# The second feed-forward layer of a decoder layer with the activations as the loaded operand

## The chip, the core and the metric

The kernel runs on one core of a Trainium2 chip. The core has a matrix engine (TensorE, PE in the profile; PEld is its loading of the stationary operand), VectorE (DVE), ScalarE (ACT), GpSimd (POOL) and queues that issue DMAs (SyncE's is SPq, ScalarE's is ACTq). The metric is the device time of one execution in microseconds, as the median of several runs. A matmul here loads one operand of 128 rows by up to 128 columns (the stationary one) and streams the other past it; its result has one row per column of the stationary operand and one column per column of the streamed one, and it lands in PSUM, which VectorE and ScalarE can read and GpSimd isn't asked to.

## The reference

The input is 64 sequences of 64 tokens with 128 features, and a context of the same shape. Three parts follow each other, each added to its input: a gated recurrence over the tokens, a cross attention with gates and a running maximum, and a feed-forward layer with three experts. The last one is what the change touches:

```
xf = layernorm(x)
top1 = argmax(softmax(xf @ gate_w.T))                 # two routed experts
masked = xf[None] * one_hot(top1).T[:, :, None]       # unrouted tokens are zero
h = relu(einsum('end,edh->enh', masked, w1) + b1)     # hidden 512
expert_out = einsum('enh,ehd->end', h, w2) + b2
shared = relu(xf @ sw1 + sb1) @ sw2 + sb2             # an expert for all tokens
x = x + expert_out.sum(axis=0) + shared
```

Every token gets all three output biases, so their sum is one row of 128 numbers.

## The kernel before

All numbers are 32-bit. The tokens are worked in 8 groups of 512 (16 sequences, half of their tokens). The recurrence takes 64 serial steps, each a small matmul (L863), a tanh on ScalarE (L630) and one VectorE instruction (L1141); groups 0 to 3 need the first 32 steps, groups 4 to 7 all of them. For each group the output product of the recurrence follows (L1014, four matmuls of 128 columns with the states as the stationary operand), the attention, and the feed-forward layer.

Of the feed-forward layer of one group: the normalised rows are turned on PE into features by tokens (L784 into the bank `ps_mix`), split into a high and a low part, and the first layer makes 12 blocks of 128 hidden features by 512 tokens, each of three matmuls (L948 to L950) into one of two banks. ScalarE adds the bias, takes the relu and writes `hid` (L715, three buffers). The second layer adds 12 blocks up in one bank, `ps_l2`, with the weights as the stationary operand (L959, one matmul of 512 columns for each block). Its result is features by tokens, so ScalarE evicts it with the sum of the three biases (`y_out`, L721, into `y_t`), PE turns it with four transposes into `ps_mix` (`y_turn`, L784), VectorE adds it to the residual `x2` (`o`, L1216), and SyncE stores four pieces (L463). The first block of the next group waits for the eviction.

`ps_mix` is one bank for seven uses: the output product, the turns and some small products; each waits for the reader of the one before. `fill` are matmuls on PE that compute nothing that is used (L975).

The order of the work is written out by hand in `PLAN`: each operation has a slot for each of its uses, and each engine goes through the slots from 0 up and issues what stands there; within an engine the order is that of the slots, and semaphores guard the data. The feed-forward layer's first matmul has slot 427. `table` loads the set of ScalarE's functions that has both the exponential and the logarithm ahead of their use; where it isn't there, the program gets loads where the next function needs them.

```
mix_ops = ("out_product", "y_turn", "e1_turn", "q_turn", "gates", "a_cols", "x3_turn")
```

GpSimd does, among other things, the states' subtraction (L505), the roots of the variances (L482 and L484), the mask of the attention's decay (L585), the sum of the input and the recurrence's output bias (L494) and the difference of the expert inputs (`e0`, L570).

Of the kernel before, what the change touches and what calls it, by code (L numbers as in the profile page):

```python
# [5 lines left out]
ALU = mybir.AluOpType  # L6
# [5 lines left out]
P = 128  # L12
# [19 lines left out]
    "load_chunk": (None, None, 8, 38, 61, 109, 162, 227),  # L32
    "prep_stats0": (None, 13, 21, 52, 80, 142, 199, 281),
    "prep_stats1": (None, 16, 23, 55, 87, 172, 201, 284),
    "prep_aggr": (None, 19, 32, 58, 101, 180, 241, 308),
    "prep_rstd": (None, 22, 35, 62, 104, 189, 248, 322),
    "prep_norm0": (None, 27, 42, 74, 124, 210, 264, 341),
    "prep_norm1": (None, 30, 46, 94, 150, 215, 265, 370),
    "prep_turn": (None, 33, 57, 103, 158, 224, 272, 373),
    "prep_xt": (None, 37, 66, 108, 166, 226, 275, 378),  # L40
    "prep_inp0": (None, 44, 70, 134, 175, 230, 330, 385),
    "prep_inp1": (None, 47, 72, 137, 178, 240, 333, 389),
    "prep_inp_out": (None, 49, 78, 143, 185, 249, 335, 411),
    "prep_gate0": (None, 50, 82, 148, 197, 257, 376, 416),
    "prep_gate1": (None, 53, 86, 152, 202, 261, 381, 418),
    "prep_gate_out": (None, 56, 92, 156, 208, 282, 386, 420),
# [3 lines left out]
    "base_a": (None, 68, 118, 169, 235, 323, 405, 540),  # L50
    "residual_base": (128, 133, 329, 437, 651, 671, 763, 843),
    "out_product": (225, 292, 426, 536, 658, 751, 841, 925),
# [7 lines left out]
    "q_turn": (256, 338, 461, 580, 694, 780, 877, 965),  # L60
    "q_out": (259, 339, 466, 584, 697, 783, 880, 970),
    "q_heads0": (286, 343, 477, 622, 725, 821, 907, 979),
    "q_heads1": (289, 344, 504, 624, 728, 824, 910, 1016),
    "gates": (263, 346, 470, 587, 699, 787, 882, 977),
    "softplus": (268, 356, 474, 590, 702, 791, 886, 982),
    "scans": (270, 363, 483, 596, 714, 797, 892, 989),
    "bounce": (279, 369, 489, 602, 718, 803, 898, 993),
    "a_cols": (306, 371, 502, 627, 727, 808, 913, 1002),
    "a_cols_out": (309, 375, 518, 636, 735, 812, 916, 1004),
    "mask": (312, 383, 520, 638, 738, 815, 918, 1005),  # L70
    "arg": (318, 417, 534, 650, 750, 839, 926, 1020),
    "qk": (307, 360, 532, 645, 754, 834, 920, 1028),
    "decay_exp": (325, 423, 543, 657, 753, 842, 930, 1027),
# [3 lines left out]
    "h_n": (347, 465, 581, 695, 781, 865, 950, 1044),  # L77
    "h_square": (351, 468, 585, 698, 785, 878, 958, 1046),
# [85 lines left out]
def decoder_layer(nc, x, ctx_in, w_a, w_b, w_in, b_in, w_gate, b_gate, w_out, b_out,  # L164
# [3 lines left out]
    with ExitStack() as stack:  # L168
# [423 lines left out]
        def _(act):  # L592
# [85 lines left out]
            for n in range(SLOTS):  # L678
# [28 lines left out]
                for m in at("relu", n):  # L707
# [5 lines left out]
                    if m == 0:  # L713
                        act.wait_ge(b2_ready, 1)
# [678 lines left out]
```

## Time and profile before

| | |
|---|---|
| time, median of 3 runs | 323.65 us (323.44 to 326.69) |
| the profiled execution | 324.29 us, its span 322.5 us |
| granted clock of TensorE over the span | 0.991 |
| PE busy | 302.7 us, 94% |
| DVE busy | 213.5 us, 66% |
| ACT busy | 161.8 us, 50% |
| POOL busy | 110.5 us, 34% |

The span goes from the first to the last instruction of one profiled execution; the execution's own time is 1.8 us longer. Busy is the time in which an engine had an instruction. Matmuls are pipelined: a single one shows longer than its share of a stream, so the price of one in a stream is read from the starts of neighbours or from the chain of waits, which counts only what each step adds.

### The profile page before, as it was taken

What the parts mean: (1) busy time and instruction counts of PE and PEld (TensorE: products, weight loads), DVE (VectorE), ACT (ScalarE), POOL (GpSimd) and SP (SyncE); (2) the same over time, 40 slices, a digit from 0 to 9 for tenths busy, and PEclk for the clock granted to TensorE, in tenths of its full rate; (3) what the DMA queues carried; (4) which work ended last, traced back from release to release, by engine and by line L of the source; (5) the groups of instructions that cost most, each with busy time, mean ns of one, the idle gap of its engine ahead of it and who ended that gap; (6) DMA issues with size and microseconds to landing.
All of it is one profiled execution on the core that took longest, in us unless ns stands there. A gap on an engine that the chain in (4) does not pass through costs nothing.

```text
span 322.5 us, 6479 instructions
## 1 busy us (share of the span) xinstructions
PE 302.7 (94%) x2247; PEld 218.3 (68%) x2247; DVE 213.5 (66%) x677; ACT 161.8 (50%) x346; POOL 110.5 (34%) x137
## 2 busy tenths in 40 slices
PE   1989999999899999999999999999999999999993
PEld 1768886887788766776766576667666665666651
DVE  2255454586878879688788978888769794454001
ACT  2445554464475474466466344544644454454540
POOL 3832536508033604331653345154341312310300
PEclk9999999999799999999999999999999999999998
DMA  4733210612012004102021200040020003100002
GB/s 120 240 106 101 77 55 2 163 36 68 2 49 53 0 4 99 32 3 61 7 74 28 67 0 3 13 120 14 21 68 0 0 4 98 36 0 2 0 0 65
DMA packets 24001, 15.24 MB, mean 47 GB/s; under 512 B 2569, under 2 KB 21538, under 8 KB 23970
## 3 DMA queue, kind: packets, MB, share of 16 engines
q1 hardware_dynamic: 23394, 14.58, 17.0%
q8 instruction: 18, 0.29, 0.4%
q10 hardware_dynamic: 576, 0.26, 0.3%
q14 instruction: 13, 0.11, 0.1%
HBM read 12.67 MB, written 2.16 MB: 46 GB/s over the span
## 4 chain that ended last, share of the span: by engine, by line
PE 80%; DVE 8%; issue 3%; ACT 3%; POOL 1%; SPq 1%; DMA 1%; DVEq 0%; POOLq 0%; ACTq 0%
PE ps_l L959 24%; PE ps_l L948 7%; PE ps_l L950 6%; PE ps_l L949 6%; PE ps_att L1066 5%; PE ps_pre L863 4%; PE ps_mix L784 4%; PE ps_mix L975 4%; DVE q_nat L1115 3%; PE ps_att L1078 2%; PE ps_mix L1042 2%; PE ps_l L815 2%; PE ps_mix L1014 2%; PE ps_pre L854 2%; PE ps_l L828 2%
## 5 line engine op out<-in xcount | busy, mean ns | idle before, releaser
L959 PE MATMUL ps_l<-hid,w_sb 128*128 128x512 f32 x192 | 93.0, 595 | 0.0
L715 ACT ACTIVATE hid<-ps_l,bias_cols 128x512 f32<-128x512 f32 x96 | 65.3, 687 | 55.1 <-PE ps_l L950 46.9
L948 PE MATMUL ps_l<-x_hi,w_hi 128*128 128x512 f32 x96 | 53.9, 561 | 0.0
L959 PEld LDWEIGHTS ps_l<-hid,w_sb 128*128 128x128 f32 x192 | 34.5, 189 | 20.5 <-issue 14.1
L950 PE MATMUL ps_l<-x_hi,w_lo 128*128 128x512 f32 x96 | 37.8, 394 | 0.0
L949 PE MATMUL ps_l<-x_lo,w_hi 128*128 128x512 f32 x96 | 37.6, 392 | 0.0
L630 ACT ACTIVATE ps_pre<-ps_pre 128x64 f32<-128x64 f32 x62 | 13.0, 209 | 37.8 <-PE ps_pre L863 37.8
L1141 DVE SCALAR_TENSOR_TENSOR neg_tg<-neg_tg,ps_pre 128x64 f32<-128x64 f32 x62 | 13.4, 216 | 26.6 <-ACT ps_pre L630 26.3
L863 PEld LDWEIGHTS ps_pre<-neg_tg,a_neg 128*128 128x128 f32 x122 | 21.2, 193 | 10.8 <-DVE neg_tg L1141 6.2
L505 POOL TENSOR_TENSOR s_t<-c,neg_tg 128x384 f32<-128x384 f32 (+1 forms) x16 | 17.8, 1120 | 31.3 <-PE ps_mix L1014 22.5
L585 POOL TENSOR_TENSOR decay<-causal,a_cols 128x1024 f32<-128x1024 f32 x8 | 15.4, 1924 | 36.1 <-ACT a_cols L758 36.1
L948 PEld LDWEIGHTS ps_l<-x_hi,w_hi 128*128 128x128 f32 x96 | 18.1, 189 | 10.4 <-issue 7.4
L863 PE MATMUL ps_pre<-neg_tg,a_neg 128*128 128x64 f32 x122 | 22.5, 267 | 2.2 <-DVE neg_tg L1141 1.5
L949 PEld LDWEIGHTS ps_l<-x_lo,w_hi 128*128 128x128 f32 x96 | 18.2, 190 | 9.1 <-issue 7.7
L482 POOL TENSOR_SCALAR var_g<-mv_g 128x4 f32<-128x4 f32 x16 | 3.7, 231 | 59.3 <-DVE mv_g L1110 58.8
L570 POOL TENSOR_TENSOR x_hi<-x_hi 128x512 fp32r<-128x512 f32 x8 | 10.3, 1292 | 33.3 <-DVE x_lo L1230 33.3
L950 PEld LDWEIGHTS ps_l<-x_hi,w_lo 128*128 128x128 f32 x96 | 18.0, 188 | 4.2
L1296 DVE SCALAR_TENSOR_TENSOR c_diag<-ps_att,decay 64x1024 f32<-64x1024 f32 x16 | 19.5, 1218 | 2.1 <-PE ps_att L1066 1.9
L1216 DVE TENSOR_TENSOR x<-ps_mix,x 128x512 f32<-128x512 f32 x8 | 5.5, 686 | 21.2 <-PE ps_mix L784 21.2
L975 PE MATMUL ps_mix<-w_nat,ident 128*128 128x256 f32 x62 | 18.4, 397 | 1.0 <-DVE g_i L1251 0.8
L484 POOL TENSOR_TENSOR rstd_g<-var_g,minus_half 128x4 f32<-128x4 f32 x16 | 18.1, 1132 | 1.3
L1078 PEld LDWEIGHTS ps_att<-v_ones,c_diag 128*64 128x64 f32 x512 | 15.6, 138 | 4.3 <-DVE c_diag L1296 3.4
(186 smaller groups left out, 580.0 us busy)
## 6 DMA issues: line engine op xcount, KB each, us to landing
arg<-row_scratch SPq DMA_DIRECT2D x16, 256.0 KB, 4.0
ctx_nat<-in_ctx SPq DMA_DIRECT2D x8, 256.0 KB, 3.7
x_g<-in_x SPq DMA_DIRECT2D x32, 64.0 KB, 2.2
out_x<-x SPq DMA_DIRECT2D x32, 64.0 KB, 1.8
x_tb<-in_x SPq DMA_DIRECT2D x14, 128.0 KB, 2.9
w_sb<-in_L_ffn_w SPq DMA_DIRECT2D x1, 512.0 KB, 6.2
w_nat<-in_L_ffn_w SPq DMA_DIRECT2D x1, 512.0 KB, 7.4
row_scratch<-nm_rows SPq DMA_DIRECT2D x32, 2.0 KB
```

The lines of the kernel that those rows point to most:

```text
L484: pool.tensor_tensor(dst, ve, minus_half[:, 0:width], ALU.pow).then_inc(signal, 1)
L505: pool.tensor_tensor(s_t[:, :, lo:hi], c2[:, t0 + lo + 1:t0 + hi + 1, b0:b0 + GB].rearrange("p t b -> p b t"), w2n[:, t0 + lo:t0 + hi, b0: ...
L715: act.activation(hid[:, m % 3, :], ps_l1[k % 2][:], ACT.Relu, bias=bias_cols[:, k:k + 1]).then_inc(hid_ready, 1)
L863: pe.matmul(pre_at(t), a_neg[:], w2n[:, t - 1, :], start=False, stop=True, skip_group_check=True).then_inc(pre_ready, 1)
L948: pe.matmul(ps_l1[k % 2][:], w1_hi[:, e, col:col + P], x3_hi[:, e, :], start=True, stop=False)
L949: pe.matmul(ps_l1[k % 2][:], w1_hi[:, e, col:col + P], x3_lo[:, e, :], start=False, stop=False)
L950: pe.matmul(ps_l1[k % 2][:], w1_lo[:, e, col:col + P], x3_hi[:, e, :], start=False, stop=True).then_inc(l1_done, 1)
L959: pe.matmul(ps_l2[:], w2_sb[:, k, :], hid[:, n % 3, :], start=(k == 0), stop=(k == NK - 1)).then_inc(l2_done, 1)
L975: pe.matmul(ps_mix[:, 0:2 * P], ident[:], w_nat[:, 0:2, :].rearrange("p n d -> p (n d)"), start=True, stop=True)
L1066: last = pe.matmul(ps_att[S * j:S * j + S, r // 2, m * P:(m + 1) * P], ctx_t[:, b0 + b, :], q_heads[:, b].rearrange("p h s -> p (h s)"), s ...
L1078: last = pe.matmul(ps_att[S * b:S * b + S, m // 2, col:col + DH + 1], c_diag[:, R * b + NH * m + h].rearrange("p j s -> p (j s)"), v_ones[ ...
L1296: last = dve.scalar_tensor_tensor(c_diag[r, :, j, :], ps_att[r].rearrange("p a (c s) -> p (a c) s", s=SH), DH ** -0.5, decay[r], ALU.mult, ...
```

## The change

The second layer swaps its operands: for each block, four matmuls each load 128 tokens of `hid` (hidden features by tokens) and stream the 128x128 weights of the block. The result lands in `ps_l2` as tokens by features. The eviction `y_out`, the turn `y_turn` and the buffer `y_t` are removed. `o` on VectorE reads `ps_l2` itself and adds it to `x2`; the first block of the next group waits for `o`. The biases are now rows: two DMAs bring them to all partitions, GpSimd adds them up once (`b2`) and adds the sum to `x2` for each group (`x2_base`), after `x2` has been normalised and before `o`. Of the last group's store, SyncE issues two of the four pieces and ScalarE two. All slots of `PLAN` are new, with 27 fillers where there were 31, and the loads at the start stand in another order. The lines of the table that the text names, and the code:

```diff
 PLAN = {
...
-    "softplus": (268, 356, 474, 590, 702, 791, 886, 982),
...
-    "h_rstd": (362, 487, 600, 706, 801, 885, 968, 1053),
...
-    "y_out": (560, 665, 752, 850, 945, 1019, 1091, 1130),
-    "y_turn": (597, 670, 759, 855, 946, 1023, 1125, 1132),
-    "o": (610, 677, 764, 861, 948, 1026, 1127, 1133),
-    "store": (676, 686, 822, 863, 1008, 1029, 1128, 1134),
...
-    "table": (267, 583, 691, 692),
...
+    "softplus": (269, 348, 475, 589, 691, 794, 882, 967),
...
+    "h_rstd": (361, 482, 588, 694, 781, 873, 961, 1042),
...
+    "o": (579, 678, 771, 859, 947, 1024, 1080, 1121),
+    "store": (583, 680, 776, 911, 949, 1027, 1083, 1124),
...
+    "b2": (390,),
...
+    "table": (268, 655, 778, 1094),
...
+    "x2_base": (541, 546, 744, 747, 831, 988, 1059, 1066),
 }
...
-        mix_ops = ("out_product", "y_turn", "e1_turn", "q_turn", "gates", "a_cols", "x3_turn")
+        mix_ops = ("out_product", "e1_turn", "q_turn", "gates", "a_cols", "x3_turn")
...
+        def store_lanes(eng, g, r):
+            b0, s0 = first_batch(g), SH * half(g)
+            dst = out[b0 + r:b0 + GB:BPT, s0:s0 + SH, :].rearrange("k s d -> s k d")
+            eng.dma_start(dst, x2[SH * r:SH * r + SH, g % 3]).then_inc(stored[g % 3], 16)
...
             def load_rows(k):
+                if k == 3:
+                    sp.dma_start(b2_rows[:, 0:2, :], b2.partition_broadcast(P)).then_inc(rows_loaded[3], 16)
+                    sp.dma_start(b2_rows[:, 2, :], sb2.partition_broadcast(P)).then_inc(rows_loaded[3], 16)
+                    return
...
+                    for r in range(BPT if g < NG - 1 else BPT // 2):
+                        store_lanes(sp, g, r)
...
+                for _ in at("b2", n):
+                    pool.wait_ge(rows_loaded[3], 32)
+                    then(pool.tensor_tensor(b2_rows[:, 0, :], b2_rows[:, 0, :], b2_rows[:, 1, :], ALU.add))
+                    settle()
+                    pool.tensor_tensor(b2_rows[:, 0, :], b2_rows[:, 0, :], b2_rows[:, 2, :], ALU.add).then_inc(b2_ready, 1)
+                for g in at("x2_base", n):
+
+                    pool.wait_ge(x3_ready, g + 1)
+                    pool.wait_ge(b2_ready, 1)
+                    pool.tensor_tensor(x2[:, g % 3], x2[:, g % 3], b2_rows[:, 0, :].unsqueeze(1).to_broadcast([P, NTL, D]),
+                                       ALU.add).then_inc(x2_based, 1)
...
-                for g in at("y_out", n):
-
-                    act.wait_ge(l2_done, NK * (g + 1))
-                    if g >= 1:
-                        act.wait_ge(y_done, g)
-                    act.activation(y_t[:], ps_l2[:], ACT.Identity, bias=b2_sum[:]).then_inc(y_t_ready, 1)
...
+            act.wait_ge(o_ready, NG)
+            for r in range(BPT // 2, BPT):
+                store_lanes(act, NG - 1, r)
...
                 if k == 0 and g >= 1:
-                    pe.wait_ge(y_t_ready, g)
+                    pe.wait_ge(o_ready, g)
...
-                pe.matmul(ps_l2[:], w2_sb[:, k, :], hid[:, n % 3, :], start=(k == 0), stop=(k == NK - 1)).then_inc(l2_done, 1)
+                for m in range(NTL):
+                    last = pe.matmul(ps_l2[:, m * P:(m + 1) * P], hid[:, n % 3, m * P:(m + 1) * P], w2_sb[:, k, :],
+                                     start=(k == 0 and m == 0), stop=(k == NK - 1), skip_group_check=True)
+                last.then_inc(l2_done, 1)
...
-                for g in at("y_turn", n):
-                    mix_free("y_turn", g)
-                    pe.wait_ge(y_t_ready, g + 1)
-                    transposes(ps_mix, y_t[:].rearrange("p (k m) -> p k m", k=NTL)).then_inc(y_done, 1)
...
-                    dve.wait_ge(y_done, g + 1)
-                    dve.tensor_tensor(x2[:, g % 3], ps_mix[:].rearrange("p (k m) -> p k m", k=NTL), x2[:, g % 3],
+                    dve.wait_ge(l2_done, NK * (g + 1))
+                    dve.wait_ge(x2_based, g + 1)
+                    dve.tensor_tensor(x2[:, g % 3], ps_l2[:].rearrange("p (k m) -> p k m", k=NTL), x2[:, g % 3],
                                       ALU.add).then_inc(o_ready, 1)
```

In the new table ScalarE's relus around slot 590 stand at 577, 593, 596, 603 and 609, its tanhs at 584 and 607, and PE's second-layer blocks at 587, 591, 595 and 601, with first-layer products at 581, 599 and 604. The bias rows are loaded at slot 105.

## Rows read from the trace of the kernel before

**Rows 1.** The page, part 1: busy time, share of the span, instructions.
```profile
PE 302.7 (94%) x2247; PEld 218.3 (68%) x2247; DVE 213.5 (66%) x677; ACT 161.8 (50%) x346; POOL 110.5 (34%) x137
```
**Rows 2.** Busy time of each engine in two stretches.
```profile
20.00:106.90 86.90, 82.07 (x642) 69.31 (x643) 58.16 (x230) 44.91 (x113) 36.15 (x40) 0.98 0.21 56
106.90:316.70 209.80, 207.19 (x1550) 138.65 (x1548) 148.72 (x419) 108.36 (x205) 64.09 (x60) 1.00 0.12 29
```
**Rows 3.** The same view, the fillers of L975 alone (PE, PEld).
```profile
20.00:106.90 86.90, 16.75 (x56) 9.16 (x56) 0.98 0.21 56
```
**Rows 4.** All waits of PE, 106.9 to 316.7: in total, times, longest.
```profile
PE ps_mix L784 <- DVE q_nat L1115: 2.6, 5, 0.7
```
**Rows 5.** The chain that ended last, its end: start, duration, what.
```profile
313.44 0.23 PE ps_l L950
313.67 1.72 PE ps_l L959 x4
315.39 0.44 PE ps_mix L784 x4
315.83 0.88 PE ps_l L959 x2
...
316.72 0.70 ACT y_t L721
...
318.22 0.69 DVE x L1216
```
**Rows 6.** Timeline of PE around 162 and 243 us: start, duration, what.
```profile
162.45 1.05 PE L1014 MATMUL ps_mix<-w_out_t,s_t 128*128 128x128 f32 x8
163.34 0.59 PE L959 MATMUL ps_l<-hid,w_sb 128*128 128x512 f32 x1
...
242.51 1.16 PE L1014 MATMUL ps_mix<-w_out_t,s_t 128*128 128x128 f32 x8
...
243.75 0.40 PE L949 MATMUL ps_l<-x_lo,w_hi 128*128 128x512 f32 x1
```
**Rows 7.** Timeline of PE's weight loads around 162 us.
```profile
161.60 0.19 PEld L959 LDWEIGHTS ps_l<-hid,w_sb 128*128 128x128 f32 x1 [0.24 <-issue]
...
162.46 0.86 PEld L1014 LDWEIGHTS ps_mix<-w_out_t,s_t 128*128 128x128 f32 x7 [0.24 <-issue]
```
**Rows 8.** The chain that ended last, around 92 us: one filler.
```profile
92.19 0.49 PE ps_mix L975 x2
```
**Rows 9.** The store's issues, L463: duration ns min/median/max, first and last start.
```profile
L463 SPq DMA_DIRECT2D out_x<-x x32: 315/444/1884, 166.1 to 320.3; - x32
```
**Rows 10.** Groups of ScalarE: table loads by line; busy us, mean ns, idle before.
```profile
L630 ACT ACT_TABLE_LOAD x2 | 2.6, 1283 | 0.0
L751 ACT ACT_TABLE_LOAD x2 | 2.6, 1283 | 0.0
L776 ACT ACT_TABLE_LOAD x2 | 2.6, 1283 | 0.0
```
**Rows 11.** Timeline of ScalarE around 88 us.
```profile
88.09 1.28 ACT L751 ACT_TABLE_LOAD   x1
89.38 0.31 ACT L751 ACTIVATE ln_f<-abs_f 128x128 f32<-128x128 f32 x1
```
**Rows 12.** GpSimd's instructions of L494: duration ns min/median/max.
```profile
L494 POOL TENSOR_TENSOR x_g<-x_g,b_out_rows x8: 1264/1286/2268, 39.4 to 214.5; 128x512 f32<-128x512 f32 x8
```
**Rows 13.** Timeline of GpSimd around 159 us.
```profile
158.97 2.27 POOL L494 TENSOR_TENSOR x_g<-x_g,b_out_rows 128x512 f32<-128x512 f32 x1
```
**Rows 14.** Timeline of VectorE around 160 us: two products of the router.
```profile
160.01 1.37 DVE L1362 CUSTOM_DVE_ANT_0 x_e<-x,route_diff 128x128 f32<-128x128 f32 x1
...
161.32 0.28 DVE L1362 CUSTOM_DVE_ANT_0 x_e<-x,route_diff 128x128 f32<-128x128 f32 x1
```
**Rows 15.** Timeline of PE: the first FFN matmul.
```profile
102.98 0.48 PE L948 MATMUL ps_l<-x_hi,w_hi 128*128 128x512 f32 x1
```
**Rows 16.** VectorE's sum: its waits over the span, in total, times, longest.
```profile
DVE x L1216 <- PE ps_mix L784: 21.2, 5, 17.0
```

More of the change, by code:

```diff
@@ new lines @@
+    "softplus": (269, 348, 475, 589, 691, 794, 882, 967),
+    "scans": (272, 361, 483, 602, 698, 799, 889, 971),
+    "bounce": (278, 367, 490, 606, 702, 805, 895, 975),
+    "a_cols": (286, 372, 492, 620, 706, 812, 900, 982),
+    "a_cols_out": (290, 375, 496, 625, 708, 814, 903, 986),
+    "mask": (294, 378, 499, 628, 711, 816, 906, 992),
+    "arg": (327, 423, 526, 648, 733, 833, 922, 1003),
+    "qk": (323, 391, 508, 623, 707, 818, 920, 999),
+    "decay_exp": (333, 428, 533, 656, 738, 838, 925, 1007),
[3 rows of a table added]
@@ new lines @@
+    "h_n": (353, 467, 569, 681, 759, 861, 950, 1029),
+    "h_square": (355, 470, 573, 685, 761, 866, 952, 1034),
+    "h_var": (357, 478, 575, 689, 774, 869, 959, 1038),
+    "h_rstd": (361, 482, 588, 694, 781, 873, 961, 1042),
+    "h_y": (376, 491, 597, 705, 785, 876, 964, 1044),
[7 rows of a table added]
+    "route": (411, 518, 644, 727, 823, 914, 1001, 1075),
[10 rows of a table added]
+    "relu": (434, 443, 458, 484, 487, 493, 500, 510, 520, 530, 537, 551, 560, 571, 577, 593, 596, 603, 609, 619,
[10 rows of a table added]
+    "store": (583, 680, 776, 911, 949, 1027, 1083, 1124),
@@ new lines @@
+    "ctx_evac": (38, 75, 113, 179, 221, 284, 319, 387),
+    "rest_turn": (32,),
+    "rest_out": (102,),
+    "load_small": (8,),
+    "load_group": (7, 66, 310, 325, 590, 629, 720, 786),
+    "load_rows": (9, 4, 2, 105),
+    "load_w1": (0, 3),
+    "load_w2": (120, 62),
+    "fill": (399, 364, 352, 16, 275, 251, 356, 213, 381, 368, 170, 148, 409, 238, 407, 273, 362, 486, 384, 22, 19,
+        12, 359, 354, 143, 296, 208),
+    "v_mm": (42, 81, 119, 183, 241, 288, 331, 404),
+    "v_out": (46, 86, 133, 191, 257, 297, 336, 418),
@@ L200, in decoder_layer @@
         half_neg_bgate = sb("half_neg_bgate", [P, 1])
-        b2_sum = sb("b2_sum", [P, 1])
-        b2_part = sb("b2_part", [P, 1])
+        b2_rows = sb("b2_rows", [P, 3, D])
         a_pos = sb("a_pos", [P, P])
@@ L280, in decoder_layer @@
         hid = sb("hid", [P, 3, TOK])
-        y_t = sb("y_t", [P, TOK])
         io_loaded, ab_loaded, w_loaded = sem("io_loaded"), sem("ab_loaded"), sem("w_loaded")
-        rows_loaded = [sem(f"rows_loaded{n}") for n in range(3)]
+        rows_loaded = [sem(f"rows_loaded{n}") for n in range(4)]
         w1_loaded, w2_loaded = [sem(f"w1_loaded{n}") for n in range(2)], [sem(f"w2_loaded{n}") for n in range(2)]
@@ L459, in _ @@
                     sp.wait_ge(o_ready, g + 1)
-                    b0, s0 = first_batch(g), SH * half(g)
-                    for r in range(BPT):
-                        dst = out[b0 + r:b0 + GB:BPT, s0:s0 + SH, :].rearrange("k s d -> s k d")
-                        sp.dma_start(dst, x2[SH * r:SH * r + SH, g % 3]).then_inc(stored[g % 3], 16)
+                    for r in range(BPT if g < NG - 1 else BPT // 2):
+                        store_lanes(sp, g, r)
             for n in range(3):
@@ L698, in _ @@
                                    ACT.Copy).then_inc(rest_copied, 1)
-                for _ in at("b2", n):
-                    act.wait_ge(rest_copied, 3)
-                    then(act.activation(b2_part[:], bias_cols[:, NK:NK + 1], ACT.Identity, bias=bias_cols[:, NK + 1:NK + 2]))
-                    settle()
-                    act.activation(b2_sum[:], b2_part[:], ACT.Identity, bias=bias_cols[:, NK + 2:NK + 3]).then_inc(b2_ready, 1)
                 for j in at("w_hi", n):
```

129 lines of the change are left out of this document (50 added, 79 removed), and 78 rows, old and new, of the table PLAN.

## The prediction

> **What bounds the kernel now.** The page's first part comes first: the matrix engine (PE) is busy 94% of the span, VectorE 66%, ScalarE 50%, GpSimd 34% [rows 1]. The end of a busy matmul is modelled, so next come the stretches and the engine's waits. Up to 106.9 us PE has 82.07 us of work in 86.9, and fillers, which compute nothing, are 16.75 us of it [rows 2, 3]: there the recurrence and the first group's chain set the pace. From 106.9 to 316.7 us PE is busy 207.19 of 209.80 us, and its only waits, five for the normalised queries, are 2.6 us together [rows 2, 4]. That stretch is bound by PE's own work: a microsecond of matmul removed there is a microsecond off the end, one added is one on. The chain of waits at the end shows a second, short stage: the last matmul of the second layer, ScalarE's eviction, the turn, VectorE's sum, and then the store [rows 5].
>
> **The second layer, 96 blocks.** A block was one 512-column matmul in two passes; it becomes four matmuls of 128 columns in eight. The trace has the old form back to back: 1.72 us for two, 0.86 a block [rows 5]. It also has the new form, exactly: the output product at L1014 loads 128x128 f32 activations and streams 128 columns of f32 weights, four matmuls, eight records. Between two second-layer matmuls it starts at 162.45 and its follower at 163.34: 0.89 us [rows 6]. The old form's loads take 0.19 us; eight of them end to end would be 1.5 us, but seven of the new form's stand in 0.86 us, beside the passes [rows 7]. So a block costs 0.03 more, and 96 cost +2.9 us. The bounds: 0 if the same columns cost the same time (0.86), and 1.01 us from the slowest L1014: it starts at 242.51 after other matmuls, and the second pass after it starts at 243.75, less 0.23 for the first [rows 5, 6]: +0.15 a block, or +14 us. I take 0.89, since its neighbours are those that the new blocks have.
>
> The row of the loads bears on a rule of the Trainium skill. TensorE: Matmul & The Clock Gate, Part 3, The mechanism, says that weight loads overlap a running matmul only where the row groups differ, and here all 128 rows are used by both. By that, six more loads a block would show in full. The row with seven loads inside 0.86 us disagrees, and it decides.
>
> **The turn goes.** Four transposes take 0.44 us of PE in the chain, at 315.39 [rows 5]. Seven of the eight lie in the bound stretch: -3.1 us. The eighth is counted in the tail. Of the fillers placed after the first FFN matmul the order before had two, the order after has one: -0.5 us, by the 0.49 that one takes in the chain [rows 8]. The three fewer before it save nothing: that stretch waits for the recurrence.
>
> **The tail.** Before, the last matmul ends at 316.71 and the sum starts at 318.22 [rows 5]; after, the sum reads the bank of the second layer at once: -1.5 us. The store's four issues take 0.444 us each on SyncE's queue, and the last begins at 320.3 [rows 9]. Two queues with two issues each bring the last issue forward by 2 x 0.444: -0.9 us, or 0 if ScalarE's queue starts late. Nothing is queued behind ScalarE's wait there: it is its last act.
>
> **ScalarE.** Eight evictions of 0.70 us are removed [rows 5]. ScalarE is busy 108 of 209.8 us in the bound stretch [rows 2], so I give nothing for them. But the order changes the table loads. Where no preload stands ahead, a logarithm and the exponential after it draw one load each; with a preload there is one, and one back at the next tanh [rows 10]. Before, the variance root of group 2 and the softplus of group 3 shared the preload at slot 583: two loads. After, they stand at 588 and 589 with no preload (the next is at 655): a load for the logarithm, one for the exponential, one for the next logarithm, one back at the tanh in 607: four. That is 2 x 1.283 = 2.6 us more [rows 10] of ScalarE in a place where the relus at 593, 596 and 603 wait behind it in order, and PE waits for their output. PE has two blocks and one first-layer product to do meanwhile. Bounds 0 and 2.6, taken 1.3, between, as the cover is about half.
>
> Of the price of a load: a load of 1.28 us from 88.09, and the next activation at 89.38, 0.01 after it [rows 11]. The Trainium skill, ScalarE: Activation LUTs, What ACT_TABLE_LOAD costs, adds a drain of 1.38 us to each switch; the sum by it would be 2.8 us higher. The rows show no such gap.
>
> **GpSimd and VectorE.** The bias rows are added to the residual on GpSimd, eight times, with the form of L494: 1.286 us at the median [rows 12], 10 us in all. GpSimd is busy 64 of 209.8 us [rows 2]; behind its wait for the normalised rows stand the first-expert difference, the decay mask and the roots of the next groups. The same kind of sum holds up VectorE: while L494 ran from 158.97 to 161.24, the first product of the router took 1.37 us against 0.28 for the second [rows 13, 14]. The cover is VectorE's idle time, 61 us of the bound stretch [rows 2]; without it, 1.1 us a hit, up to 8.7. VectorE's sum itself is unchanged, 0.69 [rows 5]. I take 0 for this edit. The two broadcast loads of the biases on SyncE stand ahead of four loads of the context, half of the second layer's weights and two chunks of input; they are issued at slot 105, and two issues at 0.444 us [rows 9] delay loads whose readers come 60 slots and more later: 0. The two small bias sums on ScalarE: 0.
>
> **A new wait.** The first block of a group now waits for VectorE's sum of the group before, where it waited for ScalarE's eviction. Both take 0.7 us [rows 5]. In the new order PE has other work between the two blocks at each of the seven borders; the least, from group 2 to 3 and from 6 to 7, is two products of the first layer, three passes of 0.23 each, and a turn of 0.44 [rows 5]: 1.8 us. Queued behind the sum on VectorE are the next group's normalisation and rest; PE, behind its wait, holds everything. Taken as 0; the price is in the rivals.
>
> **The order as a whole** is new. What PE does before the first FFN matmul is the same but for about 1 us; that stretch ends at 102.98 [rows 15]. Its length hangs on the recurrence and on one group's chain, with 4.8 us of idle and 16.75 of fillers as the room on one side [rows 2, 3]; I take 0, and 3 us either way.
>
> **Sum.** +2.9 - 3.1 - 0.5 - 1.5 - 0.9 + 1.3 = -1.8 us. The profiled execution took 324.29 us, 1.8 of it outside the span of 322.5, so it becomes 322.5; it lay 0.64 above the median of the three runs, 323.65, so the median becomes 321.8. The runs spread over 1% themselves, so under 1%, or 3.2 us, is no change that can be told. Its own range is 318.5 to 325.
>
> **Rivals.** (1) The new order shortens the first stretch. For: everything after is bound by PE's work, so a gain there passes whole to the end, and one filler of 0.49 us in the chain is not needed work [rows 8]. Against: the recurrence has the same steps. 3 us more: 318.8. Chance 0.22.
> (2) Slower: VectorE becomes the gate at the borders. Place: the seven borders between groups, where PE's next block waits for the sum. For: VectorE is busy 148.7 of the 209.8 us [rows 2], works in order, and is held up by GpSimd, which gets more. Against: its sum stood waiting for the turn before, 21.2 us in five places, 17.0 of them in one at the end [rows 16], so it was early and not late. The sum without it is -1.8, so above 0.3 us a border the kernel gets slower; above 0.7 by more than 1%. With 1 us at each of seven: 328.8. Chance 0.12.
> (3) The eight short passes cost more between first-layer products. With 0.95, halfway between 0.89 and 1.01, 96 blocks give 5.8 us more: 327.6; no gain is left from 0.91. Chance 0.09.
> (4) Loads don't hide. Six more of 0.19 [rows 7] on 96 blocks: 109 us more, 431. Against it stands the row of the loads [rows 7]. Chance 0.01.
> (5) The change doesn't do what it says: the eviction is not gone but has moved into the sum, and what was removed was no bound. Then only the block's price stays: 323.65 + 2.9 = 326.5. Against: the turns are PE work in a bound stretch. Chance 0.04.
>
> **How the numbers follow.** The forecast has 0.52; about 0.12 of it lies under 320.4. Faster by over 1%: 0.12 + 0.21 = 0.33. Slower by over 1% (above 326.9): 0.08 from (2), 0.06 from (3), 0.01 from (4), 0.03 from the forecast's and (5)'s upper ends: 0.18. The rest is 0.49. The range takes in (1) with 2 us more and the lower part of (2) and (3): 316.8 to 327.5.
>
> **What would show it.** The second layer's records go from 192 to 768; from the first pass of a block to its follower 0.89, or 0.95 or more for (3). The turn of y_t and its eviction are gone; at the end the sum follows the last matmul within 0.1 us, and two queues issue the store. ScalarE has two table loads more, at its lines of the logarithm and the exponential. PE's waits in the bound stretch name the sum in VectorE for (2), and a relu if my table step was too small. The first FFN matmul starts within 3 us of 102.98, or I am wrong about the order. The prediction fails most easily on what it takes as 0: the order, and VectorE.

## The result and the profile after

The changed kernel takes 326.39 us, median of 12 runs (324.81 to 329.34), against 323.65 of 12 runs of the kernel before: ratio 1.0087 [1.0061, 1.0112]. It is 0.9% slower; the forecast was 321.8. The profiled execution took 326.32 us, its span 324.5 (before: 324.29 and 322.5), 2.0 more; that of the kernel before lay 0.64 above its median. Ratios, here and below, compare the fast runs, with a 95% interval in brackets; one run of `both_mends`, of 328.17 us, is slow and counts in its median only.

The page, part 1, of the changed kernel; it answers to [rows 1]:

```profile
PE 300.1 (92%) x2783; PEld 263.0 (81%) x2783; DVE 216.9 (67%) x677; ACT 160.8 (50%) x340; POOL 120.2 (37%) x147
```

Busy time of each engine up to the first matmul of the feed-forward layer and from there to the last one (start and end, length, then PE, PEld, DVE, ACT, POOL, the clock); it answers to [rows 2], with cuts at this kernel's own places:

```profile
20.00:104.80 84.80, 75.76 (x617) 63.52 (x616) 57.35 (x218) 42.29 (x110) 32.89 (x38) 1.00 0.25 66
104.80:320.80 216.00, 211.87 (x2115) 189.73 (x2114) 153.04 (x431) 111.29 (x205) 77.11 (x71) 1.00 0.12 30
```

All waits of PE in the second of these stretches (in total, times, longest); they answer to [rows 4]:

```profile
PE ps_mix L1022 <- DVE x_lo L1232: 1.7, 1, 1.7
PE ps_l L953 <- ACT hid L723: 1.4, 1, 1.4
PE ps_l L965 <- ACT hid L723: 0.7, 1, 0.7
PE ps_mix L789 <- DVE q_nat L1119: 0.3, 1, 0.3
```

The end of the chain that ended last; it answers to [rows 5]:

```profile
313.37 1.79 PE ps_l L965 x16
...
318.14 2.69 PE ps_l L965 x24
320.83 0.02 issue
320.85 0.69 DVE x L1221
```

The last store, timelines of SyncE's and ScalarE's queues; they answer to [rows 9]:

```profile
321.57 0.79 SPq L368 DMA_DIRECT2D out_x<-x  x2
...
321.58 0.86 ACTq L368 DMA_DIRECT2D out_x<-x  x2
```

And the first matmul of the feed-forward layer on PE's timeline, which answers to [rows 15]:

```profile
104.86 0.48 PE L953 MATMUL ps_l<-x_hi,w_hi 128*128 128x512 f32 x1
```

Much stands there as it was forecast: 1.79 for two blocks and 2.69 for three, so 0.895 and 0.897 a block; no turn of `y_t`; the sum 0.02 us after the last matmul; two issues on each queue. Yet the first matmul comes 1.9 us later than before, and the stretch from it to the last matmul's end is 320.83 - 104.86 = 215.97 long, against 316.71 - 102.98 = 213.73. What follows the last matmul went from 322.5 - 316.71 = 5.8 to 324.5 - 320.83 = 3.7. So +1.9 + 2.2 - 2.1 = +2.0, the whole difference of the spans.

From the starts of neighbours on PE's timeline, the second stretch divides as follows (us of PE that each kind of work takes for itself; `both_mends` and `all_mends` are experiments, below):

| | before | changed | split | both_mends | all_mends |
|---|---|---|---|---|---|
| both layers' matmuls | 154.9 | 158.5 | 158.4 | 158.3 | 158.6 |
| turn of `y_t` | 2.9 | 0 | 2.9 | 0 | 0 |
| fillers | 0.55 | 0.65 | 0.54 | 0.65 | 0.65 |
| all other PE work | 52.9 | 52.8 | 52.9 | 52.5 | 52.8 |
| PE waits | 2.6 | 4.0 | 2.4 | 0.9 | 0.9 |
| the stretch | 213.7 | 216.0 | 217.0 | 212.3 | 212.9 |

### The profile page after: what moved, and what is told of

It is laid out like the page before. It is cut to its first block and busy times, and to the rows that moved or that the text cites. A ratio compares the mean times of both kernels' runs of the same rounds, so it can differ in the third digit from the quotient of the medians.

```text
span 324.5 us, 7557 instructions
## 1 busy us (share of the span) xinstructions
PE 300.1 (92%) x2783; PEld 263.0 (81%) x2783; DVE 216.9 (67%) x677; ACT 160.8 (50%) x340; POOL 120.2 (37%) x147
## 5 line engine op out<-in xcount | busy, mean ns | idle before, releaser
L965 PEld LDWEIGHTS ps_l<-w_sb,hid 128*128 128x128 f32 x768 | 94.0, 192 | 5.3 <-ACT hid L723 1.3
L965 PE MATMUL ps_l<-w_sb,hid 128*128 128x128 f32 x768 | 96.8, 276 | 0.7 <-ACT hid L723 0.7
L953 PE MATMUL ps_l<-x_hi,w_hi 128*128 128x512 f32 x96 | 43.8, 456 | 1.4 <-ACT hid L723 1.4
L868 PEld LDWEIGHTS ps_pre<-neg_tg,a_neg 128*128 128x128 f32 x122 | 20.5, 192 | 9.4 <-DVE neg_tg L1145 7.3
L953 PEld LDWEIGHTS ps_l<-x_hi,w_hi 128*128 128x128 f32 x96 | 18.2, 190 | 4.5 <-ACT hid L723 1.7
L1221 DVE TENSOR_TENSOR x<-ps_l,x 128x512 f32<-128x512 f32 x8 | 5.5, 685 | 18.7 <-PE ps_l L965 18.7
L1119 DVE TENSOR_SCALAR x<-x,mv_g,rstd_g 128x128 f32<-128x128 f32 x32 | 13.0, 469 | 7.3 <-POOL rstd_g L488 7.2
L983 PE MATMUL ps_mix<-w_nat,ident 128*128 128x256 f32 x54 | 15.6, 395 | 2.2 <-DVE g_i L1256 1.5
L488 POOL TENSOR_TENSOR rstd_g<-var_g,minus_half 128x4 f32<-128x4 f32 x16 | 17.0, 1065 | 1.3
```

The source lines that it names most:

```text
L488: pool.tensor_tensor(dst, ve, minus_half[:, 0:width], ALU.pow).then_inc(signal, 1)
L868: pe.matmul(pre_at(t), a_neg[:], w2n[:, t - 1, :], start=False, stop=True, skip_group_check=True).then_inc(pre_ready, 1)
L953: pe.matmul(ps_l1[k % 2][:], w1_hi[:, e, col:col + P], x3_hi[:, e, :], start=True, stop=False)
L965: last = pe.matmul(ps_l2[:, m * P:(m + 1) * P], hid[:, n % 3, m * P:(m + 1) * P], w2_sb[:, k, :], start=(k == 0 and m == 0), stop=(k == NK ...
L983: pe.matmul(ps_mix[:, 0:2 * P], ident[:], w_nat[:, 0:2, :].rearrange("p n d -> p (n d)"), start=True, stop=True)
```

## Where PE waits, and behind what

ScalarE's timeline around the second wait of the list (144 to 151 us):

```profile
144.73 1.28 ACT L776 ACT_TABLE_LOAD   x1
146.03 0.22 ACT L776 ACTIVATE h_ln<-h_var 128x16 f32<-128x16 f32 x1
146.26 1.28 ACT L778 ACT_TABLE_LOAD   x1
147.56 0.22 ACT L778 ACTIVATE h_rstd<-h_ln 128x16 f32<-128x16 f32 x1
...
148.39 1.28 ACT L753 ACT_TABLE_LOAD   x1
149.68 0.31 ACT L753 ACTIVATE ln_f<-abs_f 128x128 f32<-128x128 f32 x1
149.90 1.25 ACT L723 ACTIVATE hid<-ps_l,bias_cols 128x512 f32<-128x512 f32 x2
```

This is the place that the prediction named: three loads for a logarithm, an exponential and a logarithm, with the relu behind them. PE's first-layer matmul starts at 150.62, after 1.36 us without work.

GpSimd's timeline before the longest wait, then VectorE's and PE's:

```profile
186.95 1.33 POOL L498 TENSOR_TENSOR x_g<-x_g,b_out_rows 128x512 f32<-128x512 f32 x1 [1.62 <-DMA x_g<-in_x]
188.24 2.99 POOL L601 TENSOR_TENSOR x<-x,b_rows 128x512 f32<-128x512 f32 x2
```

```profile
187.19 1.12 DVE L1371 TENSOR_SCALAR pick<-route 128x4 f32<-128x4 f32 x1
188.34 1.75 DVE L1373 TENSOR_TENSOR x_e<-x,pick 128x512 f32<-128x512 f32 x1
190.01 2.30 DVE L1292 TENSOR_TENSOR decay<-decay,arg 128x1024 f32<-128x1024 f32 x1
192.24 0.68 DVE L1232 TENSOR_TENSOR x_lo<-ps_mix,x_hi 128x512 fp32r<-128x512 f32 x1
```

```profile
192.97 1.16 PE L1022 MATMUL ps_mix<-w_out_t,s_t 128*128 128x128 f32 x8 [1.73 <-DVE x_lo L1232]
```

Three sums stand in a row on GpSimd, the output bias of L498 and two groups' `x2_base`, until 191.2. During them three VectorE instructions take about 1 us more each than they do elsewhere in this trace. Around 102 us GpSimd runs nothing, and the same three take:

```profile
102.26 0.17 DVE L1371 TENSOR_SCALAR pick<-route 128x4 f32<-128x4 f32 x1
102.47 0.69 DVE L1373 TENSOR_TENSOR x_e<-x,pick 128x512 f32<-128x512 f32 x1
...
103.81 1.22 DVE L1292 TENSOR_TENSOR decay<-decay,arg 128x1024 f32<-128x1024 f32 x1
```

The low part of the turned rows is queued behind them on VectorE; until it is read, `ps_mix` is not free, and PE's output product, which takes that bank next, waits 1.73 us with all of PE behind it.

## The experiments

The kernel before was run beside each set and took 323.83, 323.85, 323.99 and 324.20 us. The experiments' tables are written in fewer lines than the changed kernel's, so the same code has line numbers 22 lower in most of them (L931 for L953).

**The smaller matmuls alone** (`split`), in the kernel before; everything else, the eviction and the turn too, stays:

```diff
-                pe.matmul(ps_l2[:], w2_sb[:, k, :], hid[:, n % 3, :], start=(k == 0), stop=(k == NK - 1)).then_inc(l2_done, 1)
+                for m in range(NTL):
+                    last = pe.matmul(ps_l2[:, m * P:(m + 1) * P], w2_sb[:, k, :], hid[:, n % 3, m * P:(m + 1) * P],
+                                     start=(k == 0 and m == 0), stop=(k == NK - 1), skip_group_check=True)
+                last.then_inc(l2_done, 1)
```

> The kernel before in its own order, with each second-layer matmul of 512 columns cut into four of 128 and nothing else: the weights stay the loaded operand, eviction and turn stay. It prices the short passes alone. My theory (a block costs 0.03 to 0.042 us more): 2.9 to 4.0 us more than before, about 327. The rival that the short passes cost more beside first-layer products (0.95 us a block): 8.6 us more, about 332. If the price is nothing: 323.65.

327.56 us, ratio 1.0119 [1.0094, 1.0144]: +3.9. In its chain two blocks take what they take in the changed kernel:

```profile
317.13 1.78 PE ps_l L960 x16
```

The price is that of four matmuls instead of one, whichever operand is loaded. By the table above it is 3.5 us of PE here and 3.6 in the changed kernel, 0.036 to 0.038 a block.

**The whole change in the order of before** (`swap_old_order`). The slots are those of the kernel before; `o` takes the slots of `y_out`, and each bias sum stands one slot behind its group's `e0`:

```diff
-    "o": (579, 678, 771, 859, 947, 1024, 1080, 1121),
+    "o": (560, 665, 752, 850, 945, 1019, 1091, 1130),
...
-    "x2_base": (541, 546, 744, 747, 831, 988, 1059, 1066),
+    "x2_base": (460, 579, 691, 780, 877, 963, 1040, 1095),
```

> The whole change in code, but in the order of the kernel before: the sum stands where the eviction stood, the bias sum right behind each first-expert difference on GpSimd. Theory (the loss lies in the new order, not in the swapped operands): blocks +4.0, turns -2.9, tail -2.1, so 1 us less than before, about 322.7. Rival (the swap itself loses, through the blocks or through waits for VectorE's sum): 326 or more, as the changed kernel.

324.48 us, ratio 1.0017 [1.0000, 1.0035]. Most of the loss belongs to the order; but the change itself, without its order, is no gain either. Of the expected gain of 1.0 its trace has the turns (-2.9) and the tail (-2.1), but against them stand 4.3 for the blocks, 0.4 more of waits for `q_nat` (3.0) and a first matmul 0.5 later: 0.2 more than before, in the two profiled executions.

**The first stretch in the order of before** (`old_start`), in the changed kernel: all slots under 427, among them

```diff
-    "load_chunk": (None, None, 10, 33, 55, 96, 144, 205),
+    "load_chunk": (None, None, 8, 38, 61, 109, 162, 227),
...
-    "prep_turn": (None, 28, 51, 91, 139, 201, 262, 341),
+    "prep_turn": (None, 33, 57, 103, 158, 224, 272, 373),
```

> The changed kernel with the slots before 427, the first feed-forward matmul, taken from the kernel before. Theory (the new order starts the first feed-forward matmul 1.9 us later, and that passes whole to the end): about 1.9 us less than the changed kernel, 324.5. Rival (what is gained at the start is lost again in the bound stretch, where waits take it up): 326.4 as the changed kernel.

326.52 us, ratio 1.0092 [1.0069, 1.0116]: no gain. The trace shows why this does not yet speak for the rival. The two halves were joined so that the matmul of recurrence step 48 came to stand just ahead of the first matmul of the feed-forward layer. PE's timeline of this kernel:

```profile
104.01 0.43 PE L846 MATMUL ps_pre<-neg_tg,a_neg 128*128 128x64 f32 x2 [1.20 <-DVE neg_tg L1123]
104.28 1.11 PE L1000 MATMUL ps_mix<-w_out_t,s_t 128*128 128x128 f32 x8
105.14 0.48 PE L931 MATMUL ps_l<-x_hi,w_hi 128*128 128x512 f32 x1
```

The low part of the layer's input was ready at 102.05, against 101.58 in the kernel before, but PE waited 1.20 us for VectorE with that step, and the layer started at 105.14.

**Without the bias sums** (`no_bias_sum`):

```diff
-                for g in at("x2_base", n):
-
-                    pool.wait_ge(x3_ready, g + 1)
-                    pool.wait_ge(b2_ready, 1)
-                    pool.tensor_tensor(x2[:, g % 3], x2[:, g % 3], b2_rows[:, 0, :].unsqueeze(1).to_broadcast([P, NTL, D]),
-                                       ALU.add).then_inc(x2_based, 1)
...
-                    dve.wait_ge(x2_based, g + 1)
```

> The changed kernel without GpSimd's eight sums of residual and bias row, so the output lacks the second layer's biases. Theory (two of these sums at 188 us hold up VectorE, whose late remainder holds the mixed bank and PE for 1.7 us): 1.7 us less than the changed kernel, 324.7, and the wait of the output product at 193 us gone. Rival (GpSimd's sums are hidden, as I had forecast): the same 326.4.

325.79 us, ratio 1.0050 [1.0026, 1.0073]; 0.6 under the changed kernel, a third of what the theory said. The wait at 193 us is gone from the trace, and the stretch behind the first matmul is 213.8 long, 2.1 less. But in that execution the first matmul came at 106.61. The start of the changed order moves from execution to execution, and it hid the gain; the next section separates the two and says what moves it.

**The table loads** (`preload`), in the changed kernel:

```diff
-    "table": (268, 655, 778, 1094),
+    "table": (268, 588, 655),
```

> The changed kernel with only the placing of the forced loads of ScalarE's table mended: one more ahead of the third head rstd, and the two that only repeat what is loaded already left out, so 10 loads where it had 14. Theory (the three loads from 144.7 to 149.7 us let TensorE wait 1.36 us for the relu that follows): that wait shrinks to under 0.5 us and the time is about 1.0 to 1.4 us below the changed kernel, 325.0 to 325.4. Rival (the wait only moves to the next producer, the group's chain being late anyway): 326.4, and TensorE's idle time in the bound stretch stays at 4.0 us.

326.40 us, ratio 1.0060 [1.0033, 1.0087]. By the median the rival holds. But in the trace the wait at 150 us is gone, and ten loads are left of fourteen; the next section shows why the median does not tell. The two preloads at 778 and 1094 were not replaced by anything: in the changed kernel they had loaded what was there.

**The bias sums moved** (`bias_behind`), each one slot behind its group's `e0`:

```diff
-    "x2_base": (541, 546, 744, 747, 831, 988, 1059, 1066),
+    "x2_base": (461, 565, 678, 773, 859, 947, 1023, 1090),
```

> The changed kernel with its eight bias sums on GpSimd moved right behind the same group's e0 product, so that no two stand back to back; nothing else. Theory (the pair at 188 to 194 us stretches three VectorE operations, and the out product behind them waits 1.73 us): the wait is gone, the time falls by about 1.7, to 324.7. Weaker form, as leaving the sums out gave only 0.6: 325.8. Rival (the sums cost their place wherever they stand, since they hold VectorE for 1.1 us each): 326.4 or above, with new TensorE waits near the new places.

325.06 us, ratio 1.0033 [1.0006, 1.0059]: 1.3 less. The wait at 193 us is gone, and no new one comes. Behind its first matmul this execution takes as long as the one without the sums (219.4 and 219.5 us, next section): spread out, they cost nothing that shows.

**Both edits** (`both_mends`), the two diffs above together.

> Both edits together, the loads and the bias sums, in the changed kernel. Theory, if the two waits add up: 3.1 us below the changed kernel, 323.3, with TensorE idle under 1.5 us in the bound stretch. If they share their slack with the wait for the out product that both delay: 324.5. Rival (the loss lies in the first stretch, up to the first matmul of the FFN): within 1 us of the changed kernel, 325.5 to 326.5.

324.07 us, ratio 0.9995 [0.9968, 1.0021]: 2.3 less. PE's waits behind 104 us in this kernel:

```profile
PE ps_l L943 <- ACT hid L701: 0.7, 1, 0.7
PE ps_mix L767 <- DVE q_nat L1097: 0.2, 1, 0.2
```

**The new first stretch in the old order** (`new_start`): `swap_old_order` with the slots under 427 of the changed kernel, the reverse of the diff of `old_start`.

> The swap in the order of before, which ran in 324.48 us, with only the first stretch (up to the first matmul of the FFN) taken from the changed kernel's order. Theory (the new first stretch brings that matmul 1.9 us later, as the two profiles show): 326.4, with the first matmul of the FFN near 105 us. Rival (its start differs between executions by as much as between the two orders, so the difference of two profiles says nothing, and the loss lies behind it): 324.5, within 0.5.

326.63 us, ratio 1.0093 [1.0056, 1.0130], against 324.48 without it: +2.1. The theory holds for the time. In the profiled execution, the slowest of the seven (329.21), the first matmul came at 107.87 and not near 105; what moved it there is in the next section.

**One load moved** (`chunk_first`), in `both_mends`:

```diff
-    "load_chunk": (None, None, 10, 33, 55, 96, 144, 205),
+    "load_chunk": (None, None, 7, 33, 55, 96, 144, 205),
```

> The kernel with both edits (324.07 us), with one load moved on SyncE's queue: the third chunk of activations, which the new order issues at 16.2 to 18.0 us behind four loads of x_g and the small weights, goes ahead of them; it can be issued from 13.4 us on, when the first chunk's turn frees its buffer. Theory (the new first stretch is late because the eighth step of the recurrence hangs on that load: it is issued at 14.96 us in the kernel before and the step comes at 28.6 us; 29.4 to 32.3 us in the new order): the step comes back to 28.6 or before and the time falls by 1 to 2 us, to 322.0 to 323.0. Rival (the new first stretch loses its time in the order of VectorE's and TensorE's work, with data there in time): 324.1.

324.11 us, ratio 0.9993 [0.9969, 1.0017]; `both_mends` has 324.07. The load was issued at 13.68, 3.3 us earlier than in `both_mends`; the eighth step of the recurrence came at 28.97 instead of 29.67, but the eleventh 4.91 us later in both, where the kernel before needs 3.73. The gain of 1 to 2 us did not come: the load is not what the new first stretch mainly lacks. Whether it gives a part (in the profiled executions the first matmul comes 0.85 earlier) is taken up in the next section.

**All three edits** (`all_mends`): `both_mends` with the first stretch of before, and step 48 where the order of before has it, behind the first matmul of the layer (`step_w` 428, `step_mm` 429, `step_th` 430; in `old_start` all three were 426).

> The kernel with both edits, with the whole first stretch in the order of before and the matmul of step 48 behind the first matmul of the FFN, where the order of before has it. Theory (the first stretch of the new order costs 2.1 us, as the run with that stretch alone gave): 322.0, the first matmul of the FFN at 103.0 to 103.5 us, and faster than the kernel before by about 1.6 us. Rival (the stretch behind is tied to the new start, as the earlier run with the old start was no faster): 324.1.

321.37 us, median of 8 runs (320.80 to 323.00), ratio 0.9913 [0.9885, 0.9941]. This version beats both kernels: 0.9% faster than before, 1.5% faster than the changed one. PE's timeline of it, to be set beside that of `old_start`:

```profile
102.16 1.05 PE L1000 MATMUL ps_mix<-w_out_t,s_t 128*128 128x128 f32 x8
102.97 0.48 PE L931 MATMUL ps_l<-x_hi,w_hi 128*128 128x512 f32 x1
```

**Step 48 put back** (`step48_ahead`): `all_mends` with those three slots at 426 again.

> The kernel with all three edits (321.37 us) with one thing put back as the earlier run with the old start had it: the gate's weighting of step 47 on VectorE and the matmul and tanh of step 48 stand just ahead of the first matmul of the FFN, not just behind it. Theory (that is why the old start alone gained nothing: in its trace TensorE waits 1.2 us there for VectorE, and everything behind it in TensorE's order waits too): the first matmul of the FFN comes 1.5 to 2.2 us later, at 104.5 to 105.2 us, and the time is 322.9 to 323.6. Rival (the place costs nothing that is not won back, and the old start gained nothing because the two waits behind it took the gain): 321.4, within 0.5.

323.06 us, ratio 0.9978 [0.9956, 1.0000]: 1.7 more than `all_mends`, as the theory said. In the profiled execution, 0.6 above the median, the first matmul comes 2.8 us later, more than the theory had. PE waits again:

```profile
104.59 0.43 PE L846 MATMUL ps_pre<-neg_tg,a_neg 128*128 128x64 f32 x2 [1.21 <-DVE neg_tg L1123]
...
105.73 0.48 PE L931 MATMUL ps_l<-x_hi,w_hi 128*128 128x512 f32 x1
```

So the old first stretch is worth what `old_start` could not show, and the place of one serial step takes most of it away.

**Two queues for the last store** (`two_queues`), in the kernel before; nothing else of the change:

```diff
-                    for r in range(BPT):
+                    for r in range(BPT if g < NG - 1 else BPT // 2):
...
+            act.wait_ge(o_ready, NG)
...
+                act.dma_start(dst, x2[SH * r:SH * r + SH, (NG - 1) % 3]).then_inc(stored[(NG - 1) % 3], 16)
```

> The kernel before with its last four stores on two queues, two on SyncE's and two on ScalarE's, and nothing else of the change. Theory: the last store is issued two issues earlier, 0.9 us less, 322.8. Rival (the end waits for the slower of two queues, and ScalarE's store takes longer to issue or to land): 323.6, within 0.3 of the kernel before.

323.76 us, ratio 0.9983 [0.9962, 1.0004]. The queues and the sum ahead of them:

```profile
317.18 3.15 SPq L463 DMA_DIRECT2D out_x<-x  x6
...
318.82 0.69 DVE L1221 TENSOR_TENSOR x<-ps_mix,x 128x512 f32<-128x512 f32 x1 [1.67 <-PE ps_mix L789]
...
319.55 0.86 ACTq L781 DMA_DIRECT2D out_x<-x  x2
```

The issues end at 320.41, 0.90 after the sum; before, with the last issue at 320.3 and 0.444 long [rows 9] and the sum's end at 318.91 [rows 5], 1.8 after it. From there to the span's end it is 2.1 us, against 1.8. So 0.6 is left of the 0.9. The median is within what the runs can tell from nothing.

## The start and the rest, kept apart

For each profiled execution, its own time is cut at the start of the first matmul of the feed-forward layer, as PE's timeline has it. "Rest" is the time less that start. "Low clock" is the time ahead of that matmul in which TensorE's granted clock was 0.50, the lower of its two levels (1.2 and 2.4 GHz); "eighth step" is the start of that step's tanh on ScalarE.

| kernel | execution | low clock, us | eighth step | first matmul | rest |
|---|---|---|---|---|---|
| before | 324.29 | 84.6 to 88.0 | 28.61 | 102.98 | 221.3 |
| two_queues | 324.28 | none | 29.84 | 103.60 | 220.7 |
| split | 327.86 | none | 29.55 | 103.23 | 224.6 |
| swap_old_order | 324.48 | none | 28.96 | 103.46 | 221.0 |
| all_mends | 321.39 | none | 28.24 | 102.97 | 218.4 |
| old_start (step 48 ahead) | 326.65 | none | 28.92 | 105.14 | 221.5 |
| step48_ahead | 323.65 | none | 29.46 | 105.73 | 217.9 |
| changed | 326.32 | none | 29.39 | 104.86 | 221.5 |
| both_mends | 323.05 | none | 29.67 | 105.20 | 217.9 |
| chunk_first | 322.13 | none | 28.97 | 104.35 | 217.8 |
| no_bias_sum | 326.13 | 24.6 to 28.0 | 31.28 | 106.61 | 219.5 |
| preload | 326.23 | 24.2 to 27.6 | 31.00 | 106.34 | 219.9 |
| bias_behind | 326.77 | 25.7 to 29.1 | 32.01 | 107.35 | 219.4 |
| new_start | 329.21 | 22.6 to 29.5 | 32.33 | 107.87 | 221.3 |

The rest is what the edits behind the start do, and it adds up: the loads alone -1.6, the sums alone -2.1, both -3.6, close to the two waits of 1.36 and 1.73. The start is early and steady in the old order (102.97 to 103.60 over five executions), later and scattered in the new one (104.35 to 107.87 over seven).

The scatter goes with the clock. In the three executions of the new order without a low clock the first matmul comes at 104.35 to 105.20, in the four with one at 106.34 to 107.87. One projection, at the same place of the same order, and the clock around it (25 to 27 us; PE, PEld, DVE, ACT, POOL, then the clock), in the changed kernel and then in `preload`:

```profile
25.00:27.00 2.00, 2.00 (x15) 1.67 (x15) 0.67 (x4) 1.38 (x3) 0.00 (x0) 1.00 0.40 117
24.61 1.03 PE L833 MATMUL ps_l<-xn_t,w_in_t 128*128 128x256 f32 x4
...
25.00:27.00 2.00, 2.00 (x7) 1.64 (x6) 0.79 (x4) 0.60 (x1) 0.00 (x0) 0.50 0.45 127
25.18 1.91 PE L811 MATMUL ps_l<-xn_t,w_in_t 128*128 128x256 f32 x4
```

From the sixth step of the recurrence to the eighth it is 5.59 us in each of the three, 7.05 to 7.10 with 3.4 us of low clock and 8.05 with 6.8. Ahead of the fall PE had stood still for 1.56 to 2.85 us, waiting for VectorE's normalised chunk (`x_tb`), until 22.6 to 23.7 us; but in the three executions without a fall it stood there for 1.56 to 1.82 us too. In the old order the longest wait there is 0.78 to 1.13, and none of its seven traces shows a fall there. Why the clock falls in one execution and not in the next stays open.

The record has the granted clock over the whole span for every run of these kernels, and the runs without a profile divide by it in the same way. `bias_behind` has six runs from 323.8 to 324.8, all at 1.000, and six from 325.4 to 326.8, all at 0.995. Medians by that clock, with the number of runs (the limit of 0.998 was chosen after the fact):

| kernel | 0.998 or more | below |
|---|---|---|
| changed | 326.3 (9) | 328.4 (3) |
| no_bias_sum | 324.8 (4) | 325.9 (5) |
| preload | 324.8 (4) | 326.6 (8) |
| bias_behind | 324.1 (6) | 326.1 (6) |
| both_mends | 323.1 (5) | 324.8 (7) |
| chunk_first | 322.4 (4) | 324.2 (8) |
| new_start | 326.1 (3) | 328.0 (4) |
| swap_old_order | 324.4 (10) | 325.4 (2) |
| all_mends | 321.4 (7) | 323.0 (1) |
| step48_ahead | 322.9 (7) | 324.0 (5) |

So the medians of the experiments compared unlike mixtures: 3 runs of 12 with a lower clock in the changed kernel, 8 of 12 in `preload`. At the higher clock the loads are worth 1.5, leaving the sums out 1.5, moving them 2.3 and both edits 3.3, near what the expectations said and what the rest shows. The new first stretch costs 1.7 at the higher clock, in the old order (326.1 for 324.4) and in the mended one (323.1 for 321.4). Moving one load in `chunk_first` gives 0.7, but its four runs (322.1 to 323.0) lie among the five of `both_mends` (322.2 to 323.2): a part of the 1.7 at most, and not settled.

One place where the new order's first stretch differs is seen on PE's timeline between two steps of the recurrence. The kernel before:

```profile
28.24 0.33 PE L863 MATMUL ps_pre<-neg_tg,a_neg 128*128 128x64 f32 x2
28.41 0.65 PE L847 MATMUL ps_pre<-inp,b_t 128*128 128x256 f32 x2
28.94 1.13 PE L854 MATMUL ps_pre<-c,a_pos 128*128 128x256 f32 x4
29.90 0.33 PE L863 MATMUL ps_pre<-neg_tg,a_neg 128*128 128x64 f32 x2
```

The changed kernel:

```profile
28.91 0.33 PE L868 MATMUL ps_pre<-neg_tg,a_neg 128*128 128x64 f32 x2
29.07 1.09 PE L833 MATMUL ps_l<-xn_t,w_in_t 128*128 128x256 f32 x4
30.00 0.60 PE L789 MATMUL ps_l<-ident,ctx_nat 128*128 128x128 f32 x4
30.44 1.03 PE L859 MATMUL ps_pre<-c,a_pos 128*128 128x256 f32 x4
31.30 0.33 PE L868 MATMUL ps_pre<-neg_tg,a_neg 128*128 128x64 f32 x2
```

Before, a step comes 1.66 us after the one ahead; in the new order 2.39, with a projection and a turn more between them. The eighth to the eleventh step take 4.90 or 4.91 in all seven executions of the new order, but in the old one 3.73 to 3.76 in three and 4.39 in two, so this place alone is not the price. In the profiled pair the eighth step comes 0.8 later and the way from it to the first matmul is 75.5 us instead of 74.4: the 1.9. That way is 75.3 to 75.5 in all seven executions of the new order, whatever the clock did before, and 73.7 to 74.7 in the five of the old one. Which of its places holds the difference was not tried by itself: the experiments exchanged whole first stretches, and only the early load was taken apart.

## Why the prediction was wrong

Forecast -1.8, measured +2.8 by the ratio, +2.0 between the two profiled executions. The failed step is **"The order as a whole is new ... I take 0, and 3 us either way"**. Put alone into the old order, the new first stretch costs 2.1 us by the medians; taken out of the mended one it gives 2.7; by the runs at the higher clock it is 1.7 both times. The forecast had no term for the clock either: in the new order it fell at 22 to 29 us in four of seven profiled executions, and each fall put 1.5 to 2.5 us on the way from the sixth step to the eighth. With the old stretch and both waits mended the same change takes 321.37, 0.4 from the forecast. That nearness is partly luck, as the terms below show.

Step by step, in us of the profiled pair, the forecast first:

- The first stretch, 0: **+1.9**. I wrote that the step fails most easily there and still gave the side that lengthens it no rival and no chance of its own, though rival (1) had one for the other side.
- The blocks, +2.9: **+3.6**, 0.038 a block for 0.03. The mechanism was right and `split` shows it alone. The row that I took, one output product, was read to a hundredth of a microsecond, which is 1 us over 96 blocks; the chain of the changed kernel has 0.895 to 0.897 a block against 0.86. Rival (3) needed 0.95 a block and is out; so is (4): seven of eight loads were hidden in the row of L1014, and the blocks run at that row's price. The Trainium skill (TensorE: Matmul & The Clock Gate, Part 3, The mechanism) lists that a load hides behind a running matmul only if the two use different row groups; the text above that list also lets a load into the background weight buffer go ahead. These runs, with all 128 rows in both, contradict the list: eight loads of 0.192 us would be 1.54 us a block end to end, and a block takes 0.90. The other way is open to them; no run here shows that it is the one taken.
- The turns, -3.1: **-2.9**. The fillers, -0.5: **+0.1**; the one that is left takes as long as the two before.
- The table loads, +1.3: **+1.36**, in the place and by the mechanism named. There were four more loads, not two; the other two stood where ScalarE had time.
- The bias sums, "I take 0 for this edit": **+1.73**. The price of a hit was right (about 1.1 us) and the choice of 0 wrong: there were three in a row, the first under L498's own sum just ahead of the two new ones. The cover that I named, 61 us of VectorE's idle time over the whole stretch, is an average; where the two sums stand, VectorE had a row of queued work and PE's bank behind it. This was offset by waits for `q_nat`, which my sum left as they were: 2.6 before, 0.3 after; and there is a new wait of 0.66 for a relu at 120 us. So PE's waits together grew by 1.4, nearly the 1.3 of the sum, in part for other reasons than mine.
- The tail, -2.4: **-2.1**. The sum follows the last matmul, -1.5 as forecast, and the last issue is 0.9 nearer to the sum. But what comes after the last issue took 0.3 longer, as in `two_queues`.
- The wait for VectorE's sum at the borders, 0: **0**. No wait of PE names L1221; rival (2) did not happen. Rival (1) came out with the other sign. Rival (5) is out: the turns' 2.9 us of PE and the eviction's place in the tail were saved.

With the forecast corrected by the first stretch, the blocks, the turns, the fillers, PE's waits as a whole and the tail: -1.8 + 1.9 + 0.7 + 0.2 + 0.6 + 0.1 + 0.3 = +2.0, the difference of the spans.

That the swap pays by itself is not shown: in the order of before it gave ratio 1.0017 [1.0000, 1.0035], and 1.7 us of the gain of `all_mends` is that PE waits less (2.6 to 0.9), which the mended order gives. No run has the kernel before in an order with those waits mended, so that rival, a better order without the swap, stays untested.

## What to carry to other kernels

When a change comes with a new order, price the order as an edit of its own: look at what stands between two steps of a serial chain, and at the one step that stands just ahead of the bound stretch; its place cost 1.7 us here. Idle time that is summed over a long stretch is no cover: look for the place where the new instruction lands and ask what is queued behind it. And cut the time at a landmark before comparing executions, and set runs side by side that had the same granted clock: here a gain of 1.5 us was invisible in a median of 12 and plain in the runs at one clock.

## What the runs showed of the hardware

Sums of two tensors on GpSimd (L498 and L601) stretched the VectorE instruction beside them by about 1 us, even a small one: 0.17 became 1.12 (128x4), 0.69 became 1.75 (128x512), 1.22 became 2.30 (128x1024). Spread out, in `bias_behind`, they cost nothing that shows; three in a row, ahead of a bank that PE needed, cost 1.73.

TensorE's granted clock fell to 0.50 at 22 to 29 us in four of seven profiled executions that issue almost the same work up to there, and not in the other three: a projection took 1.91 us in place of 1.03, and the serial chain around it lost 1.5 us in 3.4 us of low clock.

A preload of ScalarE's table took its 1.28 us also where the functions were loaded already, as here ahead of a logarithm in the changed kernel; in `preload`, without it, nothing was loaded in its place:

```profile
203.35 1.28 ACT L695 ACT_TABLE_LOAD   x1
204.65 0.21 ACT L776 ACTIVATE h_ln<-h_var 128x16 f32<-128x16 f32 x1
```
